# Relational graph layers: six relations instead of five in the early class of gathered rows

**Trace summary.** One profiled execution on the slowest core, in us unless ns is written; L12 is line 12 of the kernel. 1 busy time (PEld: TensorE's weight loads), 2 busy tenths in 40 slices (PEclk: granted clock), 3 DMA queues, 4 the chain that ended last, 5 costly groups with the idle time before them and its releaser, 6 DMA issues.

```text
span 3311.3 us, 60889 instructions
## 1 busy us (share of the span) xinstructions
PE 3133.5 (95%) x20517; PEld 2948.5 (89%) x20517; DVE 2151.8 (65%) x3923; ACT 1320.6 (40%) x2485; POOL 939.3 (28%) x994
## 2 busy tenths in 40 slices
PE   6998999999998999999998999999998999799997
PEld 6886778888887999999997999999997988799997
DVE  7898556667686631015886731025886876799998
ACT  1355233333333211113445621113444650588885
POOL 1102634444555430003445610003445610000000
PEclk9999999999998999999999999999999999999997
DMA  3134344224121345336776753336776751200001
GB/s 84 40 101 132 114 134 110 64 67 109 48 68 47 81 132 149 89 104 208 242 237 211 228 169 101 97 103 205 240 239 204 235 138 33 53 24 15 23 15 47
DMA packets 166767, 392.60 MB, mean 119 GB/s; under 512 B 34969, under 2 KB 104134, under 8 KB 166560
## 3 DMA queue, kind: packets, MB, share of 16 engines
q0 software_dynamic: 47200, 173.39, 17.4%
q1 hardware_dynamic: 81876, 153.76, 16.7%
q10 hardware_dynamic: 37484, 62.75, 6.1%
HBM read 290.42 MB, written 99.38 MB: 118 GB/s over the span
## 4 chain that ended last, share of the span: by engine, by line
PE 72%; DVE 15%; issue 5%; ACT 4%; DMA 2%; DVEq 1%; ACTq 0%; POOL 0%; SPq 0%; POOLq 0%
PE bank L803 10%; PE bank L2065 10%; PE bank L2067 10%; PE bank L2066 10%; PE bank L1092 6%; PE bank L1921 4%; PE bank L1991 4%; PE bank L825 4%; DVE arena L883 4%; PE bank L1112 3%; PE bank L897 3%; PE bank L914 2%; PE bank L2150 2%; DMA arena<-y_late,idx_slot 2%; DVE arena L889 2%
## 5 line engine op out<-in xcount | busy, mean ns | idle before, releaser
L2065 PE MATMUL bank<-w_hi,xT_hi 128*125 128x384 f32 x1920 | 650.6, 339 | 0.0
L2066 PE MATMUL bank<-w_lo,xT_hi 128*125 128x384 f32 x1920 | 649.0, 338 | 0.0
L2067 PE MATMUL bank<-w_hi,xT_lo 128*125 128x384 f32 x1920 | 648.8, 338 | 0.0
L1722 ACT COPY arena<-bank 125x384 f32<-125x384 f32 x320 | 153.6, 480 | 793.9 <-PE bank L2067 765.9
L959 POOL DMA_INDIRECT arena<-y_early,edges x204 | 229.4, 1125 | 821.2 <-DMA y_late<-arena 320.0
L1033 DVE SCALAR_TENSOR_TENSOR row_lo<-arena,edges,row_hi 128x768 fp32r<-128x768 f32 x300 | 304.3, 1014 | 125.2 <-ACT row_hi L1002 84.0
L2537 DVE CAST w_hi<-w_raw 128x2304 fp32r<-128x2304 f32 x35 | 47.6, 1359 | 517.4 <-PE bank L2067 512.2
L877 ACT ACTIVATE arena<-arena,low 125x1250 f32<-125x1250 f32 x170 | 227.7, 1340 | 329.9 <-DVE low L889 329.9
L2065 PEld LDWEIGHTS bank<-w_hi,xT_hi 128*125 128x125 f32 x1920 | 356.7, 186 | 0.0
L2066 PEld LDWEIGHTS bank<-w_lo,xT_hi 128*125 128x125 f32 x1920 | 356.6, 186 | 0.1
L2067 PEld LDWEIGHTS bank<-w_hi,xT_lo 128*125 128x125 f32 x1920 | 356.6, 186 | 0.1
(11 more groups left out here) (386 smaller groups left out, 6491.8 us busy)
## 6 DMA issues: line engine op xcount, KB each, us to landing
y_early<-arena SPq DMA_DIRECT2D x200, 180.0 KB
w_raw<-in_L_gnn_W_dram ACTq DMA_DIRECT2D x30, 1152.0 KB, 6.3
arena<-own_mask_d SPq DMA_DIRECT2D x50, 585.9 KB
y_late<-arena SPq DMA_DIRECT2D x120, 180.0 KB
h_d<-arena ACTq DMA_DIRECT2D x40, 250.0 KB
arena<-in_L_gnn_W_dram SPq DMA_DIRECT2D x5, 1536.0 KB, 10.5
arena<-h_d ACTq DMA_DIRECT2D x30, 250.0 KB
arena<-s_d SPq DMA_DIRECT2D x11, 585.9 KB
```

The costliest lines, as they stand in the source:

```text
L2065: pe.matmul(b, xT_hi[:, k, v], w_hi[:, h, k], start=(k == 0), stop=False)
L2066: pe.matmul(b, xT_hi[:, k, v], w_lo[:, h, k], start=False, stop=False)
L2067: ins = pe.matmul(b, xT_lo[:, k, v], w_hi[:, h, k], start=False, stop=(k == KD - 1))
```

**Old kernel.**

| | us |
|---|---|
| median of 2 runs | 3316.93 (3316.16 to 3317.7) |
| profiled execution, its own time | 3313.1 |
| its span in the trace | 3311.3 |
| TensorE busy | 3133.5 (95% of the span) |
| VectorE busy | 2151.8 (65%) |
| ScalarE busy | 1320.6 (40%) |
| GpSimd busy | 939.3 (28%) |

**Task.**

```python
dst = jnp.minimum((1250 * jax.random.uniform(key_3, (20000,)) ** 2.0).astype(jnp.int32), 9999)
edge_type_8 = jax.random.randint(key_13, (20000,), 0, 8, jnp.int32)
...
def _rgcn_conv(x, src, dst, etype, W, root, b):
    x_src = x[src]
    seg = dst * num_rel + etype
    sums = jax.ops.segment_sum(x_src, seg, num_segments=num_nodes * num_rel)
    cnt = jax.ops.segment_sum(jnp.ones((src.shape[0],)), seg, num_segments=num_nodes * num_rel)
    mean = sums / jnp.maximum(cnt, 1.0)[:, None]
    mean = mean.reshape(num_nodes, num_rel, -1)
    out = jnp.einsum('nri,rio->no', mean, W)
    return out + x @ root + b
h = jax.nn.relu(_rgcn_conv(x, src, dst, edge_type, W1, root1, b1))
out = _rgcn_conv(h, src, dst, edge_type, W2, root2, b2)
```

**Change tried.** The constant RA goes from 5 to 6. By the formulas that hang on it LATE becomes 40, HIDE 30 and HB 10: edges of relation 5 are in the early class, 40 products are left to put early groups between, and 30 groups lie there. `y_early` has six relations' rows, `y_late` two.

```diff
-    RA = 5
+    RA = 6
     BINS = 2 * NT
     LAG = 6
     LATE = (R - RA) * 2 * NT
```

**Outcome.** The edit cost 4.1% of the run time.

| | before | after |
|---|---|---|
| median of 2 runs, us | 3316.93 | 3451.4 (3450.81 to 3452.0) |
| ratio | | 1.0408 (95% interval 1.0387 to 1.0428) |
| profiled execution, its own time, us | 3313.1 | 3450.81 |
| its span, us | 3311.3 | 3449.1 |
| TensorE busy, us | 3133.5 | 3197.4 |

The account below looks back on a forecast made before the run. TensorE was to pace the stretch between late products and VectorE the exposed bodies after them: +115 - 29 - 16 = +70 us a layer, +140 for two, plus 10 for the clock, giving 3467 us, range 3425 to 3510.

Parts of the forecast that it names:

- 63 early groups, 11 exposed bodies and 12 late bodies a layer: Per layer with six relations: about 63 early groups, 30 hidden, 33 left in 11 bodies instead of one; 12 late bodies, not 14.
- the 54 places that just sufficed for five relations: Kernel before, each layer: 51 hidden groups and one early body of six tiles, places claimed just enough for the early groups.
- 1.39 us as saved for each group that leaves the products: Between late products: 21 groups fewer a layer, each saving its eight matmuls' 1.39 us, -29 us.
- Two late bodies fewer: Late stretch of a layer: one exposed to its gathers, one hidden behind root products, -11.5 - 4.2 = -16 us.
- 11.5 us on an exposed body: Early bodies after the last product: estimated 11.5 us each, ten more a layer, +115 us.
- 10 us on top for a lower clock: Early bodies after the products: TensorE's granted clock may fall and lengthen them a little, 10 us added.
- TensorE would be mostly idle there: Early bodies after the products: TensorE needs 4.2 us against VectorE's 9.75, so its idleness may lower its clock.
- all three additions of a body at 1.01 us each: VectorE in an early body of three groups: three additions at 1.01 us counted beside six tiles at 1.12 us.
- 9.75 us plus a guess of 1.75 for wait and turn: Exposed early body: VectorE's 9.75 us, raised to an estimated 11.5 for the last group's matmuls and the loop's turn.
- The way to no slowdown: Exposed bodies cost only TensorE's 4.2 us, -3 us a layer, about 3311 us; chance of staying within 2%: 0.03.

**Why the prediction came out.**

**Main cause.** An early group is two tiles of 128 gathered rows, and a group hidden behind a late product costs only TensorE's 1.39 us. The change leaves 30 such hidden places a layer where there were 51, as 20 products fewer come after the early class, and it adds early groups. What finds no place runs after the last product in bodies of three groups, exposed: 11 bodies a layer, where there had been one. Such a body takes 11.1 us, in which VectorE's work and the gaps of the loop follow each other and TensorE waits 3.3 us at a stretch. With the classes left as they were and the hidden places alone cut from 51 to 30, the kernel took 3411.63 us instead of 3313.24: +98 of the 134.5 us. The other 36 or so fit the larger class: three more exposed bodies a layer (+33 us) against a late stretch that is 14 to 15 us shorter, +38 us for two layers. This second part is worked out from the trace and was not run alone.

**Counts.** The prediction counted on 63 early groups, 11 exposed bodies and 12 late bodies a layer, from the 54 places that just sufficed for five relations. The gathers show 11 and 12. With five relations and 30 hidden places there were 8 exposed bodies, so that 52 to 54 groups had needed a place.

**The hidden group's price.** The prediction took 1.39 us as saved for each group that leaves the products. Products and groups come every 4.55 us after the change as before. From the first product to the first root product a layer became 80.2 and 82.9 us longer; ten more bodies of 11.1 us less 21 x 1.39 = 29 us make 82.

**The late stretch.** Two late bodies fewer were to save 16 us a layer. It became shorter by 15.0 and 13.9 us. That one of the two was exposed to its gathers (11.5 us) and the other hidden behind root products (4.2 us) is a split that no run shows.

**The body's price: size nearly right, too high in sum.** The prediction put 11.5 us on an exposed body and 10 us on top for a lower clock, a guess without a row behind it. Bodies took 11.1 to 11.2 us, and that includes the clock: with matmuls of no use in TensorE's gap the granted clock went from 0.81 to 1.00 and a body from 11.11 to 10.83 us in the first layer and from 11.20 to 10.81 in the second, so the clock was about 7 us in all. That TensorE would be mostly idle there was too strong: its matmuls are busy 69.0 of 108 us. Twenty more bodies at 0.35 us less each make 7 us, the 10 us on top fall away, and the late stretches gave back 3 us less than forecast: 14 of the 16 us between the forecast 3467 and the measured 3451.4. The Trainium skill's page "TensorE: Matmul & The Clock Gate", section "Loop structure matters more than you think", says that the loop nest decides whether matmuls stay warm, and its bad case is a long wait for a DMA between them. The wait here is for VectorE; the trace agrees, with 0.81 granted where TensorE waits 3.3 us in every body of 11.1 and 1.00 where that wait was filled.

**The body's price: one reason was wrong.** It was built from VectorE's work, with all three additions of a body at 1.01 us each in the sum. With additions of 8 columns instead of 384, VectorE had over 2 us less to do in a body, and a body came only 0.4 us sooner (0.73 with the clock kept). Only the first addition is paid: the second runs while TensorE finishes the body's last tile, for which VectorE then waits 1.1 us if the addition is small, and the third runs within the 1.77 us from its start to the next body's first instruction, which the turn of the loop takes in either case. At full clock a body is thus six tiles of 1.12 us, one addition of 0.93, 1.35 us from the start of the second addition to that of the third, and the turn of 1.77: 10.77 us, measured 10.83. With the first addition at 0.14 us, as it was with 8 columns, the same sum gives 9.98, and 10.10 was measured. The prediction's 9.75 us plus a guess of 1.75 for wait and turn came near that by counting two additions too many (2.0 us) and the gaps too low (1.75 for 3.1 us): that the two errors nearly cancel was luck. The Trainium skill's page "Perfetto Trace Analysis", section "Identifying the Most-Contended Engine", says to take the engine with the highest occupancy as the one to optimize first. VectorE's 88% in these bodies points to it, and taking work off it did shorten a body; but most of that work came back as waiting, so the busy time was no price.

**The way to no slowdown.** The prediction's rival was that gathers and VectorE run far ahead and an exposed body costs only TensorE's 4.2 us, which would have ended at about 3311 us. VectorE cannot run ahead in this program: in every body TensorE waits 3.3 us for the first low part (the part of the gathered rows that VectorE makes), and in VectorE's program order that part comes only after the last addition of the body before, which itself waits for TensorE. Nor do the gathers' bytes set the pace: with half the bytes a gather landed after 3.2 instead of 4.6 us, and a body stayed at 11.13 us. Whether another order, or more than the three row buffers, would shorten a body was not run.

**What stays open.** The 9.1 us by which the part behind the relational layers was longer in the profiled execution, with the same number of matmuls in it, goes with a granted clock of 0.94 instead of 0.96 there (TensorE busy 602.0 instead of 591.6 us). Why the clock was lower was not traced to a cause.

**What to carry to other kernels.**

Work that was hidden between longer work here cost what it takes on the engine that paces that stretch; the same work behind it cost a whole round of its own loop, 3.7 us a group instead of 1.4. So before a class boundary is moved, count the places that it leaves to hide in and the groups that look for one. When a loop runs through several engines in program order, price it from one turn to the next on the timeline and not by the sum of the busiest engine's instructions: what lies in a gap is not paid, and taking it away gained little here.

**What was not expected of the hardware.**

A lower clock in the exposed bodies was allowed for, but not that it could be had back so cheaply. With TensorE's matmuls busy 69.0 of 108 us and one pause of 3.3 us in every body, 0.81 of full speed was granted; twelve matmuls of no use in each body (2.25 us) brought 1.00 back, and TensorE still waited 1.23 us for VectorE after them. The turn of the loop on VectorE took 1.77 us from the start of the last addition to the next instruction, whether that addition took 1.02 or 0.29 us. On the chain of waits of the kernel after, 0.74 us of it is the sequencer's load of three table entries (start us, us, what):

```profile
1775.56 0.74 DVEq L1062
```

It begins 0.64 us after the last addition's start (1774.92) and before that addition ends (1775.94).
